# Later modulation rows of an adaLN transformer layer: two rows on TensorE in one step, two rows on VectorE as accumulated products

## The chip, the cores and the metric

The kernel runs on one Trainium2 chip, on all 8 cores. Each core computes two of the sixteen batches with all the weights, and no core talks to another. The metric is the device time of the slowest core, in microseconds (us).

## The reference, cut to what matters

One layer: a modulation of each batch from its vector `c`, attention, then a feed-forward part with routed low-rank experts.

```python
mod = (_silu(L0_c) @ L0_wmod).reshape(16, 6, 1, 256)
sa, ca, ga, sb, cb, gb = (mod[:, 0], ..., mod[:, 5])
ga = (2 * (ga >= 0) - 1) * jnp.maximum(jnp.abs(ga), 0.25)
gb = (2 * (gb >= 0) - 1) * jnp.maximum(jnp.abs(gb), 0.25)
h = _layernorm(x) * (1 + ca) + sa
x = x + ga * attention(h)          # 16 heads of 128, 256 tokens
h = _layernorm(x) * (1 + cb) + sb
x = x + gb * ffn(h)                # two of eight experts per token
```

`silu(c)` has 256 values per batch and each of the six rows has 256. The first layernorm needs `sa` and `ca`; `ga`, `sb`, `cb` and `gb` are needed only after the last head of a batch, and `gb` at the very end.

## The kernel before

Each matrix product in float32 is made of three passes over a high and a low part of its operands (`three_pass`): ScalarE (ACT) rounds to the high part, VectorE (DVE) or GpSimd (POOL) subtracts to get the low part, and TensorE (PE) multiplies. So every product waits for a chain over the other engines. The order on each engine is the order of the code.

Attention runs in 24 steps (`STEPS`). Steps 0 to 7 take one head for both batches; steps 8 to 15 take heads 8 to 15 for batch 0, and steps 16 to 23 the same heads for batch 1. The names that matter:

- `scores(i)` on TensorE writes `ps_s`; `maximum(i)` on VectorE reduces it (`negmax`); ScalarE exponentiates; `weigh_rows(i)` on VectorE writes `wsum`; ScalarE and GpSimd split it (`wsum_hi`, `wsum_lo`); `column_sums(i)` on TensorE uses both.
- `project(i)` on TensorE writes queries and keys (`ps_q`, `ps_k`) for a later step; ScalarE and VectorE split them (`pair_hi`, `pair_lo`).
- `weigh_values(i-2)`, `split_values_lo(i-2)` on VectorE (`values`, `values_lo`), then `project_out(i-2)` on TensorE (`ps_o`).
- GpSimd also splits the weights that stream in (`qk_lo`, `vo_lo`, `early_lo`, `late_lo`).

In a single-batch step VectorE's order is: `weigh_values(i-2)`, `maximum(i)`, `split_pair_lo` of a later step, `split_values_lo(i-2)`, `weigh_rows(i)`.

The modulation: `modulation(0, ...)` on TensorE makes rows `sa` and `ca` at the start, before the first projection. The other four rows are 16 products of a 128x128 float32 weight tile with two columns, in three lots (`MOD_TILES`): four before step 0, eight at the end of step 0, four in step 1. Each such product stands as two instructions in the trace. `copy_modulation` (step 1) copies the result from `ps_o[0]` into `modT` and adds one to `cb`; `gates` (end of step 8, `i == FULL`) makes `ga` and `gb` of it.

At the start `warm_up` has TensorE multiply a tile of ones, 16 times, while the inputs load; then `turn_tokens` transposes the normalised tokens, the first modulation runs, `warm_up(5)` follows, and `project_first` starts.

Of the kernel before, what the change touches and what calls it, by code (L numbers as in the profile page):

```python
# [9 lines left out]
ALU = mybir.AluOpType  # L10
# [4 lines left out]
P = 128  # L15
# [13 lines left out]

MOD_TILES = [range(0, 2), range(2, 6), range(6, 8)]  # L30


SA, CA, GA, SB_, CB, GB = range(6)


# [104 lines left out]
class Memory:  # L140
# [5 lines left out]
    def sb(self, name, shape, dt=F32):  # L146
        return self.ctx.enter_context(self.nc.sbuf_tensor(name, shape, dt))
# [26 lines left out]

def layer_kernel(nc, x_tok, x_chan, c_chan, mod_first, mod_rest, heads, ffn, router_w, out):
    with ExitStack() as ctx:
# [56 lines left out]
        w_first = start.sb("mod_first_sb", [P, KT, 2 * D])  # L233
        w_rest = start.sb("mod_rest_sb", [P, KT, 4 * D])
        start.again()
# [59 lines left out]
        c_chan_loaded = sem("c_chan_loaded")  # L295
        mod_first_loaded, mod_rest_loaded = sem("mod_first_loaded"), sem("mod_rest_loaded")
# [102 lines left out]
        def _(sp):  # L399
# [20 lines left out]
            load_chunk(1)  # L420
            sp.dma_start(w_rest[:], mod_rest).then_inc(mod_rest_loaded, 16)
            load_chunk(2)
            sp.dma_start(x2T[:], x_chan).then_inc(xT_loaded, 16)
            sp.dma_start(wgT[:], router_w).then_inc(wg_loaded, 16)
# [11 lines left out]
        def _(pe):  # L436
# [7 lines left out]
            def modulation(part, w, tiles):  # L444
# [5 lines left out]
                last.then_inc(mod_ready, 1)  # L450

            def turn_tokens():
                pe.wait_ge(ident_ready, 1)
# [77 lines left out]
            def project_out(i):  # L531

                if i == 0:
                    pe.wait_ge(mod_rest_copied, 2)
                pe.wait_ge(values_hi_ready, i + 1)
# [165 lines left out]

            warm_up(16)
            turn_tokens()
            pe.wait_ge(silu_ready_c, 1)
            pe.wait_ge(mod_first_loaded, 16)
# [93 lines left out]
        def _(act):  # L799
# [217 lines left out]
        def _(dve):  # L1017
# [26 lines left out]
            def copy_modulation():  # L1044
                dve.wait_ge(mod_ready, 4)
                rows = modT[:].rearrange("p r k b -> p (r k b)")[:, 2 * KT * NB:]
                nc.vector.tensor_copy(rows, ps_mod[1][:, 0:4 * KT * NB]).then_inc(mod_rest_copied, 1)
                dve.wait_ge(mod_rest_copied, 1)
# [484 lines left out]
```

## Time and profile before

| what | us |
|---|---|
| median of 3 runs (257.1 to 259.07) | 257.25 |
| the profiled execution | 258.23 |
| its span on the slowest core, core 6 | 256.4 |
| its spans on the eight cores | 253.0 to 256.4 |
| of these core 0 (mean granted clock 0.999) | 253.3 |
| TensorE busy on core 6 | 245.1 (96%) |
| VectorE / ScalarE / GpSimd busy | 172.3 / 148.8 / 140.7 |

The span runs from the first to the last instruction of a core. What lies around it (start and end of the program) is in the time and not in the span. The rows further on are of core 6 unless a group names another core.

### The profile page before, as it was taken

What the parts mean: (1) busy time and instruction counts of PE and PEld (TensorE: products, weight loads), DVE (VectorE), ACT (ScalarE), POOL (GpSimd) and SP (SyncE); (2) the same over time, 40 slices, a digit from 0 to 9 for tenths busy, and PEclk for the clock granted to TensorE, in tenths of its full rate; (3) what the DMA queues carried; (4) which work ended last, traced back from release to release, by engine and by line L of the source; (5) the groups of instructions that cost most, each with busy time, mean ns of one, the idle gap of its engine ahead of it and who ended that gap; (6) DMA issues with size and microseconds to landing.
All of it is one profiled execution on the core that took longest, in us unless ns stands there. A gap on an engine that the chain in (4) does not pass through costs nothing. (4 is left out here: it accounts for less than half of the span.)

```text
span 256.4 us, 5358 instructions; the slowest of 8 cores (253.0 to 256.4 us)
## 1 busy us (share of the span) xinstructions
PE 245.1 (96%) x1942; PEld 237.7 (93%) x1942; DVE 172.3 (67%) x391; ACT 148.8 (58%) x395; POOL 140.7 (55%) x152
## 2 busy tenths in 40 slices
PE   7899999999999999999798989999999999999994
PEld 7699999999999999999798879999999899999993
DVE  3444788788788688888967865768747684333374
ACT  2347788888987758768587476353455233222231
POOL 2325588888894636436567545683748834333320
PEclk9959999999999999999999999999999999999999
DMA  6998223344360000220220120001000001000001
GB/s 147 298 309 308 88 87 128 119 165 164 97 226 10 0 0 4 82 84 1 82 84 17 67 82 1 4 19 66 0 3 0 0 3 41 4 0 4 1 0 41
DMA packets 5786, 18.17 MB, mean 71 GB/s; under 512 B 896, under 2 KB 1408, under 8 KB 5632
## 3 DMA queue, kind: packets, MB, share of 16 engines
q1 hardware_dynamic: 5616, 17.84, 21.1%
q8 instruction: 15, 0.25, 0.4%
q14 instruction: 11, 0.09, 0.1%
q10 hardware_dynamic: 144, 0.00, 0.0%
HBM read 17.31 MB, written 0.52 MB: 70 GB/s over the span
## 5 line engine op out<-in xcount | busy, mean ns | idle before, releaser
L1387 POOL TENSOR_TENSOR wsum_lo<-wsum,wsum_hi 128x256 fp32r<-128x256 f32 (+1 forms) x24 | 22.2, 926 | 35.5 <-ACT wsum_hi L860 35.5
L1070 DVE TENSOR_REDUCE negmax<-ps_s 128x2 f32<-128x512 f32 x32 | 22.0, 689 | 17.2 <-PE ps_s L137 17.2
L1378 POOL TENSOR_TENSOR qk_lo<-raw_chunk,qk_hi 128x512 fp32r<-128x512 f32 x16 | 20.7, 1294 | 13.1 <-ACT qk_hi L820 13.1
L1410 POOL TENSOR_TENSOR first_weighted<-glu,weightT 128x256 f32<-128x256 f32 x14 | 10.3, 737 | 31.4 <-DVE glu L1197 31.4
L860 ACT CAST wsum_hi<-wsum 128x256 fp32r<-128x256 f32 (+1 forms) x24 | 11.5, 478 | 24.8 <-DVE wsum L1085 24.8
L843 ACT ACTIVATE probs<-ps_s,negmax 128x256 f32<-128x256 f32 x48 | 22.6, 474 | 2.7 <-DVE negmax L1070 2.6
L1378 POOL TENSOR_TENSOR vo_lo<-raw_chunk,vo_hi 128x512 fp32r<-128x512 f32 x16 | 20.7, 1294 | 5.4 <-ACT vo_hi L820 5.4
L1378 POOL TENSOR_TENSOR late_lo<-raw_chunk,late_hi 128x512 fp32r<-128x512 f32 x16 | 21.8, 1368 | 0.0
L135 PE MATMUL ps_o<-values_hi,vo_hi 128*128 128x256 f32 x64 | 18.7, 291 | 3.0 <-POOL values_lo L1391 3.0
L135 PE MATMUL ps_s<-pair_hi 128*128 128x256 f32 x64 | 18.4, 287 | 0.0
L137 PE MATMUL ps_s<-pair_hi,pair_lo 128*128 128x256 f32 x64 | 18.1, 283 | 0.0
L136 PE MATMUL ps_s<-pair_lo,pair_hi 128*128 128x256 f32 x64 | 18.1, 282 | 0.0
L904 ACT CAST v_hi<-second_weighted 128x256 fp32r<-128x256 f32 x14 | 5.7, 406 | 20.9 <-POOL second_weighted L1410 19.6
L136 PE MATMUL ps_o<-values_lo,vo_hi 128*128 128x256 f32 x64 | 17.8, 278 | 0.0
L137 PE MATMUL ps_o<-values_hi,vo_lo 128*128 128x256 f32 x64 | 17.8, 278 | 0.0
L137 PE MATMUL ps_k<-h_hi,qk_lo 128*128 128x256 f32 x60 | 16.8, 281 | 0.0
L137 PE MATMUL ps_q<-h_hi,qk_lo 128*128 128x256 f32 x60 | 16.8, 280 | 0.0
L136 PE MATMUL ps_k<-h_lo,qk_hi 128*128 128x256 f32 x60 | 16.8, 280 | 0.0
L136 PE MATMUL ps_q<-h_lo,qk_hi 128*128 128x256 f32 x60 | 16.8, 280 | 0.0
L135 PE MATMUL ps_q<-h_hi,qk_hi 128*128 128x256 f32 x60 | 16.8, 279 | 0.0
L135 PE MATMUL ps_k<-h_hi,qk_hi 128*128 128x256 f32 x60 | 16.8, 279 | 0.0
L1202 DVE TENSOR_TENSOR v_lo<-second_weighted,v_hi 128x256 fp32r<-128x256 f32 x14 | 8.6, 617 | 12.0 <-ACT v_hi L904 12.0
(290 smaller groups left out, 1025.2 us busy)
## 6 DMA issues: line engine op xcount, KB each, us to landing
raw_chunk<-heads SPq DMA_DIRECT2D x15, 512.0 KB, 4.7
raw_chunk<-ffn SPq DMA_DIRECT2D x12, 512.0 KB, 3.2
mod_rest_sb<-mod_rest SPq DMA_DIRECT2D x1, 1024.0 KB, 11.7
x_sb<-x_tok SPq DMA_DIRECT2D x2, 256.0 KB, 3.4
mod_first_sb<-mod_first SPq DMA_DIRECT2D x1, 512.0 KB, 6.7
raw_chunk<-heads SPq DMA_DIRECT2D x2, 256.0 KB, 8.7
x2T<-x_chan SPq DMA_DIRECT2D x1, 512.0 KB, 12.8
yT<-y_out SPq DMA_DIRECT2D x4, 128.0 KB, 1.8
```

Source lines behind the costliest of these rows:

```text
L135: nc.tensor.matmul(out, w_hi, x_hi, start=first, stop=False, **kw)
L136: nc.tensor.matmul(out, w_hi, x_lo, start=False, stop=False, **kw)
L137: return nc.tensor.matmul(out, w_lo, x_hi, start=False, stop=last, **kw)
L843: nc.scalar.activation(target, ps_s[j][:, t * S:(t + 1) * S], ACT.Exp, bias=negmax[:, n:n + 1], accum_out=rowsum[:, n:n + 1]).then_inc(pro ...
L860: nc.scalar.copy(wsum_hi[:, columns(i)], flat[:, columns(i)]).then_inc(wsum_hi_ready, 1)
L904: nc.scalar.copy(v_hi[k][(f + b) % 2][:], src[:]).then_inc(v_hi_ready[k], 1)
L1070: nc.vector.tensor_reduce(negmax[:, j * QT:(j + 1) * QT], ps_s[j][:].rearrange("p (q s) -> p q s", q=QT), AX.X, ALU.max, negate=True).then ...
L1202: nc.vector.tensor_tensor(v_lo[k][(f + b) % 2][:], src[:], v_hi[k][(f + b) % 2][:].bitcast(F32), ALU.subtract).then_inc(v_lo_ready[k], 1)
L1378: nc.gpsimd.tensor_tensor(lo, source, hi.bitcast(F32), ALU.subtract).then_inc(w_lo_ready, 1)
L1387: nc.gpsimd.tensor_tensor(wsum_lo[:, columns(i)], flat[:, columns(i)], wsum_hi[:, columns(i)].bitcast(F32), ALU.subtract).then_inc(wsum_lo ...
L1410: nc.gpsimd.tensor_tensor(target[:], glu[k][:], weightT[b][:, k, :], ALU.mult).then_inc(weighted[k], 1)
```

## The change

`MOD_TILES` goes. The weights of the four later rows come as two inputs: `mod_middle` for `ga` and `sb`, laid out as before, and `mod_by_rows` for `cb` and `gb`, transposed, so that a partition holds one output channel's 256 weights. TensorE makes `ga` and `sb` in one lot of eight products at the end of step 0. For `cb` and `gb`, VectorE multiplies the 256 weights of a partition by `silu(c)` of a batch and accumulates the sum into one column of `modT`: eight instructions of 128x256, one at the head of each of steps 8 to 15, between `weigh_values` and `maximum`. For that `silu(c)` must lie along the free dimension in every partition: TensorE spreads it by four transposes of a broadcast column (`spread_silu`) and ScalarE copies the bank to SBUF. `warm_up(16)` becomes `warm_up(10)`, the four transposes, `warm_up(8)`. Adding one to `cb` and `gates` move to the end of step 16. The DMA queue carries `mod_middle` where the whole had been, and `mod_by_rows` one chunk later.

```diff
-            warm_up(16)
+            warm_up(10)
+            pe.wait_ge(silu_ready_c, 1)
+            pe.wait_ge(ident_ready, 1)
+            spread_silu()
+            warm_up(8)
             turn_tokens()
-            pe.wait_ge(silu_ready_c, 1)
...
-            pe.wait_ge(mod_rest_loaded, 16)
-            modulation(1, w_rest, MOD_TILES[0])
...
-                if i < 2:
-                    modulation(1, w_rest, MOD_TILES[i + 1])
+                if i == 0:
+                    pe.wait_ge(mod_middle_loaded, 16)
+                    modulation(1, w_middle, range(2 * KT))
...
+            act.wait_ge(silu_spread, 1)
+            nc.scalar.copy(silu_rows[:].rearrange("p b d -> p (b d)"), ps_k[:]).then_inc(silu_rows_ready, 1)
...
+            def modulation_by_rows(n):
+                row, k, b = BY_ROWS[n]
+                if n == 0:
+                    dve.wait_ge(mod_by_rows_loaded, 16)
+                    dve.wait_ge(silu_rows_ready, 1)
+                at_least(dve, by_rows_ready, n - 1)
+                nc.vector.scalar_tensor_tensor(mod_terms[:, n % 2, :], w_by_rows[:, (row - CB) * KT + k, :], 1.0, silu_rows[:, b, :],
+                                               ALU.mult, ALU.mult, accum_out=modT[:, row, k, b:b + 1]).then_inc(by_rows_ready, 1)
...
+                if FULL <= i < FULL + len(BY_ROWS):
+                    modulation_by_rows(i - FULL)
                 for j in batches(i):
                     maximum(i, j)
...
-                if i == FULL:
+                if i == FULL + len(BY_ROWS):
                     gates()
```

The start of TensorE's program, before: 16 products of ones (`ps_q<-ones`), the tokens' transposes, the first modulation, five more products of ones.

```order
1 L441 MATMUL ps_q<-ones 128x128 x16
2 L457 MATMUL ps_s<-ident,x_sb 128x128 x8
3 L448 MATMUL ps_v<-silu_c,mod_first_sb 128x2 x8
4 L441 MATMUL ps_q<-ones 128x128 x5
5 L470 MATMUL ps_q<-h_hi,qk_hi 128x256
```

The same place now:

```order
1 L443 MATMUL ps_q<-ones 128x128 x10
2 L459 MATMUL ps_k<-ident,silu_c 128x128 x4
3 L443 MATMUL ps_q<-ones 128x128 x8
4 L466 MATMUL ps_s<-ident,x_sb 128x128 x8
5 L450 MATMUL ps_v<-silu_c,mod_first_sb 128x2 x8
6 L443 MATMUL ps_q<-ones 128x128 x5
7 L479 MATMUL ps_q<-h_hi,qk_hi 128x256
```

Two more products of ones and four transposes now stand ahead of the tokens.

VectorE in a single-batch step and the one after it, before (`values` is `weigh_values`, `negmax` is `maximum`):

```order
155 L1092 TENSOR_TENSOR values<-ps_v,colsum 128x256
156 L1070 TENSOR_REDUCE negmax<-ps_s 128x2
157 L1065 SCALAR_TENSOR_TENSOR pair_lo<-ps_q,pair_hi 128x2x256
158 L1096 TENSOR_TENSOR values_lo<-values,values_hi 128x256
159 L1078 RECIPROCAL rinv<-rowsum 128x2
160 L1081 TENSOR_SCALAR half_sum<-probs,rinv 128x256
161 L1085 SCALAR_TENSOR_TENSOR wsum<-probs,rinv,half_sum 128x256
```

Now, in step 15 (`h_32` and `xn` are the names under which `mod_terms` and `silu_rows` appear):

```order
155 L1115 TENSOR_TENSOR values<-ps_v,colsum 128x256
156 L1069 SCALAR_TENSOR_TENSOR h_32,modT<-mod_by_rows_sb,xn 128x256
157 L1093 TENSOR_REDUCE negmax<-ps_s 128x2
158 L1088 SCALAR_TENSOR_TENSOR pair_lo<-ps_q,pair_hi 128x2x256
159 L1119 TENSOR_TENSOR values_lo<-values,values_hi 128x256
160 L1101 RECIPROCAL rinv<-rowsum 128x2
```

One instruction with two inputs in SBUF has come between `values` and `negmax`.

VectorE at the end of step 16 and the head of step 17, now; before, nothing stood between the `wsum` and the `values` here:

```order
169 L1108 SCALAR_TENSOR_TENSOR wsum<-probs,rinv,half_sum 128x256
170 L1074 TENSOR_SCALAR modT<-modT 128x4
171 L1077 TENSOR_SCALAR gate_sign<-modT 128x4
172 L1078 SCALAR_TENSOR_TENSOR gate_abs<-modT 128x4
173 L1077 TENSOR_SCALAR gate_sign<-modT 128x4
174 L1078 SCALAR_TENSOR_TENSOR gate_abs<-modT 128x4
175 L1080 TENSOR_SCALAR gate_abs<-gate_abs 128x8
176 L1083 SCALAR_TENSOR_TENSOR modT<-gate_sign,gate_abs 128x4 x2
177 L1115 TENSOR_TENSOR values<-ps_v,colsum 128x256
178 L1093 TENSOR_REDUCE negmax<-ps_s 128x2
```

The addition to `cb` and the seven instructions of `gates` now stand ahead of `weigh_values(15)` and `maximum(17)`; before, the group stood at the same place one batch earlier, behind step 8.

## Rows read from the trace of the kernel before

**Rows 1.** Cores: span and mean granted TensorE clock.

```profile
core 5: 255.0 us, clock 0.993
core 6: 256.4 us, clock 0.987
```

**Rows 2.** PE timeline of core 5, start: start us, duration us, instructions, idle before.

```profile
8.67 1.92 PE L448 MATMUL ps_v<-silu_c,mod_first_sb 128*128 128x2 f32 x16
10.45 1.36 PE L441 MATMUL ps_q<-ones 128*128 128x128 f32 x10
12.46 0.58 PE L470 MATMUL ps_q<-h_hi,qk_hi 128*128 128x256 f32 x1 [0.65 <-POOL qk_lo L1378]
```

**Rows 3.** PE timeline of core 0, the first projection.

```profile
12.07 0.36 PE L470 MATMUL ps_q<-h_hi,qk_hi 128*128 128x256 f32 x1 [0.23 <-DVE h_hi L1035]
```

**Rows 4.** Windows of core 5: stretch, engines' busy time, PEclk, DMA.

```profile
12.00:14.00 2.00, 1.54 (x7) 1.54 (x8) 1.83 (x4) 1.78 (x4) 0.54 (x2) 0.56 1.01 320
```

**Rows 5.** PE and POOL timelines of core 6, second projection and its weights.

```profile
21.46 0.28 PE L135 MATMUL ps_q<-h_hi,qk_hi 128*128 128x256 f32 x1
19.46 1.28 POOL L1378 TENSOR_TENSOR qk_lo<-raw_chunk,qk_hi 128x512 fp32r<-128x512 f32 x1 [4.02 <-ACT qk_hi L820]
```

**Rows 6.** PE and POOL timelines of core 5, the same place.

```profile
19.81 0.28 PE L135 MATMUL ps_q<-h_hi,qk_hi 128*128 128x256 f32 x1
18.21 1.28 POOL L1378 TENSOR_TENSOR qk_lo<-raw_chunk,qk_hi 128x512 fp32r<-128x512 f32 x1 [3.07 <-ACT qk_hi L820]
```

**Rows 7.** PE and DVE timelines, the lot of step 1 and step 2's scores.

```profile
31.48 0.95 PE L448 MATMUL ps_o<-silu_c,mod_rest_sb 128*128 128x2 f32 x8
32.46 0.39 PE L135 MATMUL ps_s<-pair_hi 128*128 128x256 f32 x1
31.93 0.48 DVE L1085 SCALAR_TENSOR_TENSOR wsum<-probs,rinv,ps_s 128x256 f32<-128x256 f32 x1
32.33 0.68 DVE L1065 SCALAR_TENSOR_TENSOR pair_lo<-ps_k,pair_hi 128x512 fp32r<-128x512 f32 x1
```

**Rows 8.** DVE timeline, step 13, and the values_lo of step 16.

```profile
99.96 0.42 DVE L1092 TENSOR_TENSOR values<-ps_v,colsum 128x256 f32<-128x256 f32 x1
100.83 0.69 DVE L1070 TENSOR_REDUCE negmax<-ps_s 128x2 f32<-128x512 f32 x1 [0.45 <-PE ps_s L137]
...
102.14 0.69 DVE L1096 TENSOR_TENSOR values_lo<-values,values_hi 128x256 fp32r<-128x256 f32 x1
...
113.58 0.42 DVE L1096 TENSOR_TENSOR values_lo<-values,values_hi 128x256 fp32r<-128x256 f32 x1
```

**Rows 9.** POOL and PE timelines, step 13.

```profile
100.55 0.74 POOL L1387 TENSOR_TENSOR wsum_lo<-wsum,wsum_hi 128x256 fp32r<-128x256 f32 x1 [1.86 <-ACT wsum_hi L860]
101.26 1.29 POOL L1378 TENSOR_TENSOR early_lo<-raw_chunk,early_hi 128x512 fp32r<-128x512 f32 x1
103.17 0.28 PE L136 MATMUL ps_o<-values_lo,vo_hi 128*128 128x256 f32 x1
```

**Rows 10.** DVE and POOL timelines in the feed-forward part.

```profile
165.77 0.42 DVE L1202 TENSOR_TENSOR v_lo<-first_weighted,v_hi 128x256 fp32r<-128x256 f32 x1
165.93 0.85 POOL L1410 TENSOR_TENSOR second_weighted<-glu,weightT 128x256 f32<-128x256 f32 x1
```

**Rows 11.** DVE and POOL timelines: the end of gates (step 8); step 17.

```profile
82.52 0.82 DVE L1060 SCALAR_TENSOR_TENSOR modT<-gate_sign,gate_abs 128x4 f32<-128x4 f32 x2
82.51 0.75 POOL L1387 TENSOR_TENSOR wsum_lo<-wsum,wsum_hi 128x256 fp32r<-128x256 f32 x1 [3.01 <-ACT wsum_hi L860]
...
115.23 0.42 DVE L1092 TENSOR_TENSOR values<-ps_v,colsum 128x256 f32<-128x256 f32 x1
116.13 0.69 DVE L1070 TENSOR_REDUCE negmax<-ps_s 128x2 f32<-128x512 f32 x1 [0.48 <-PE ps_s L137]
...
117.42 0.69 DVE L1096 TENSOR_TENSOR values_lo<-values,values_hi 128x256 fp32r<-128x256 f32 x1
115.83 0.74 POOL L1387 TENSOR_TENSOR wsum_lo<-wsum,wsum_hi 128x256 fp32r<-128x256 f32 x1 [2.95 <-ACT wsum_hi L860]
```

More of the change, by code:

```diff
@@ L27 @@
 ROOT_SCALE = DH ** -0.25
-MOD_TILES = [range(0, 2), range(2, 6), range(6, 8)]
 SA, CA, GA, SB_, CB, GB = range(6)
+BY_ROWS = [(row, k, b) for row in (CB, GB) for k in range(KT) for b in range(NB)]
 CHUNK = 1024
@@ L172, in sb, with layer_kernel @@
         return t
-def layer_kernel(nc, x_tok, x_chan, c_chan, mod_first, mod_rest, heads, ffn, router_w, out):
+def layer_kernel(nc, x_tok, x_chan, c_chan, mod_first, mod_middle, mod_by_rows, heads, ffn, router_w, out):
     with ExitStack() as ctx:
@@ L233, in layer_kernel @@
         w_first = start.sb("mod_first_sb", [P, KT, 2 * D])
-        w_rest = start.sb("mod_rest_sb", [P, KT, 4 * D])
+        w_middle, w_by_rows = start.sb("mod_middle_sb", [P, KT, 2 * D]), start.sb("mod_by_rows_sb", [P, 2 * KT, D])
         start.again()
@@ L249, in layer_kernel @@
         h2_lo = [sb(f"h2_lo{r}", [P, KT, S], F32R) for r in range(NB)]
+        silu_rows, mod_terms = xn, h2_32
         stats2, meanvar2 = sb("ln2_stats", [P, QT, 6]), sb("ln2_meanvar", [P, QT, 2])
@@ L295, in layer_kernel @@
         c_chan_loaded = sem("c_chan_loaded")
-        mod_first_loaded, mod_rest_loaded = sem("mod_first_loaded"), sem("mod_rest_loaded")
+        mod_first_loaded, mod_middle_loaded = sem("mod_first_loaded"), sem("mod_middle_loaded")
+        mod_by_rows_loaded = sem("mod_by_rows_loaded")
         first_qk_loaded = sem("first_qk_loaded")
@@ L300, in layer_kernel @@
         silu_ready_c, mod_ready = sem("silu_c_ready"), sem("mod_ready")
+        silu_spread, silu_rows_ready, by_rows_ready = sem("silu_spread"), sem("silu_rows_ready"), sem("by_rows_ready")
         mod_copied, mod_rest_copied = sem("mod_copied"), sem("mod_rest_copied")
@@ L420, in _ @@
             load_chunk(1)
-            sp.dma_start(w_rest[:], mod_rest).then_inc(mod_rest_loaded, 16)
+            sp.dma_start(w_middle[:], mod_middle).then_inc(mod_middle_loaded, 16)
             load_chunk(2)
+            sp.dma_start(w_by_rows[:], mod_by_rows).then_inc(mod_by_rows_loaded, 16)
             sp.dma_start(x2T[:], x_chan).then_inc(xT_loaded, 16)
@@ L450, in modulation, with spread_silu @@
                 last.then_inc(mod_ready, 1)
+            def spread_silu():
+                for b in range(NB):
+                    for k in range(KT):
+                        at = b * D + k * P
+                        last = nc.tensor.transpose(ps_k[:, at:at + P], silu_c[:, k, b:b + 1].broadcast_to([P, P]), ident[:])
+                last.then_inc(silu_spread, 1)
             def turn_tokens():
-                pe.wait_ge(ident_ready, 1)
                 for t in range(NB * QT):
@@ L533, in project_out @@
                 if i == 0:
-                    pe.wait_ge(mod_rest_copied, 2)
+                    pe.wait_ge(mod_rest_copied, 1)
                 pe.wait_ge(values_hi_ready, i + 1)
@@ L1044, in copy_modulation, with gates @@
             def copy_modulation():
[L1045 to L1048, printed above, removed]
+                dve.wait_ge(mod_ready, 2)
+                rows = modT[:].rearrange("p r k b -> p (r k b)")[:, 2 * KT * NB:4 * KT * NB]
+                nc.vector.tensor_copy(rows, ps_mod[1][:, 0:2 * KT * NB]).then_inc(mod_rest_copied, 1)
+            def modulation_by_rows(n):
[6 more added lines that the diff above has]
+                                               ALU.mult, ALU.mult, accum_out=modT[:, row, k, b:b + 1]).then_inc(by_rows_ready, 1)
+            def gates():
+                dve.wait_ge(by_rows_ready, len(BY_ROWS))
                 nc.vector.tensor_scalar(modT[:, CB], modT[:, CB], 1.0, None, ALU.add).then_inc(mod_rest_copied, 1)
-            def gates():
                 dve.wait_ge(mod_rest_copied, 2)
@@ L1479, in build_program @@
     shapes = dict(x_tok=[P, NB * QT, D], x_chan=[P, KT, TOK], c_chan=[P, KT, NB], mod_first=[P, KT, 2 * D],
-                  mod_rest=[P, KT, 4 * D], heads=[HEADS, P, CHUNK], ffn=[FFN_CHUNKS, P, CHUNK], router_w=[P, KT, EXPERTS])
+                  mod_middle=[P, KT, 2 * D], mod_by_rows=[P, 2 * KT, D], heads=[HEADS, P, CHUNK], ffn=[FFN_CHUNKS, P, CHUNK], router_w=[P, KT, EXPERTS])
     ins = {name: nc.dram_tensor(name, shape, F32, kind="ExternalInput").ap() for name, shape in shapes.items()}
@@ L1514 @@
         mod_first=tiles(wmod[:, 0:2 * D]),
-        mod_rest=tiles(wmod[:, 2 * D:]),
+        mod_middle=tiles(wmod[:, 2 * D:4 * D]), mod_by_rows=tiles(wmod[:, 4 * D:].T),
     )
```

## The prediction

> **What bounds the kernel now.** I read the page first (engine shares), then the cores, then the chain of waits and the timelines around each edited place. TensorE is busy 96% of the span, so work taken off it looks like time won. The cores show where a second sum hides: the slowest, core 6, took 256.4 us at a mean granted clock of 0.987 and core 5 255.0 us at 0.993 [rows 1], while the cores whose clock stayed full took about 253. On core 5 the granted clock falls in the stretch from 12 us, to a mean of 0.56 there (between the levels of 2.4 and 1.2 GHz) [rows 4]. Ahead of it TensorE did the narrow products of the first modulation, five products of ones, and then idled 0.65 us before the first projection [rows 2]. On core 0, which kept the clock (0.999 over its span of 253.3), that idle was 0.23 us [rows 3].
>
> The profiled execution took 258.23 us, 1.8 more than its slowest span. The median, 257.25, is 1 us less; with the same 1.8 around it the slowest span of such an execution is 255.4, like core 5's. So I take core 5's terms for the median, and core 6's for the profiled execution.
>
> **What leaves TensorE.** A modulation product is two passes; 16 passes stand from 8.67 to 10.45, 0.111 us each [rows 2]. The lot before step 0 and the one in step 1 are eight passes each, 0.89 us; together 1.8 us would go. How much of it is on the path?
>
> The lot before step 0. Behind it come step 0's first scores and then the projection of head 1, which needs GpSimd's `qk_lo`. On core 6 that projection starts at 21.46; without the lot TensorE gets there at 20.57, but `qk_lo` is finished at 19.46 + 1.28 = 20.74, with some 0.05 to notice it 20.79 [rows 5]. Gain 0.67. On core 5 the projection starts at 19.81, `qk_lo` ends at 18.21 + 1.28 = 19.49, so 19.54: gain 0.27 [rows 6]. The split follows `project_first`, which the lot doesn't delay, so nothing moves it earlier.
>
> The lot in step 1. It is issued at 31.48 and step 2's scores start at 32.46, 0.98 later, though eight passes need 0.89: they already wait a little. What for is `wsum` of step 1, 31.93 + 0.48 = 32.41 [rows 7]. That `wsum` comes at the end of a chain over VectorE and ScalarE (maximum, exponentials, splits) that begins at step 0's second scores and has no modulation product in it. So this lot is hidden: without it TensorE stands idle from 31.48 to 32.46 instead. Gain 0. The next late thing is that same `wsum`. The bound from the other side is the whole 0.89.
>
> The eight products in step 0 keep place and size; their result is copied from a bank of the same name, half as long, and the copy no longer adds to `cb` there (under 0.2 us of VectorE, which the wait above may turn into nothing). Early gain: 0.27 (core 5), 0.67 (core 6); 1.8 at most.
>
> **What the start adds.** Two more products of ones (four passes) and four transposes (one pass each): 8 x 0.111 = 0.89 us ahead of the tokens' transposes. On core 0 the first projection waits for `h_hi`, that is, for the modulation behind those transposes [rows 3]; it moves by the whole 0.89, but that core has over 1.5 us to spare against core 5 in this execution. On core 5 the first projection waits for `qk_lo` [rows 2], whose weights come by DMA, and the modulation had waited from the end of the transposes to 8.67; it moves by some 0.25, under that cover: cost 0 to 0.1. Without the cover it would be 0.25. ScalarE's extra copy of 128x512 lies in its wait for the first weights: 0. The DMAs: what stands ahead of the first heads is no more than before and chunk 2 gets 512 KB less ahead of it, while what follows has the same bytes ahead: 0.
>
> **What VectorE adds in steps 8 to 15.** The nearest row for a product of 128x256 on two inputs is `wsum`: 0.48 us long, the next instruction 0.40 behind its start, so 0.08 before its end [rows 7]. Eight of them are 3.2 us. In step 13 `values` starts at 99.96 and lasts 0.42, which frees the engine at 100.30, and `negmax` starts at 100.83, after 0.45 us of idleness waiting for the scores [rows 8]. So the product runs from 100.30 to 100.70 and `negmax` isn't late, by 0.13. That would be the whole story, but for GpSimd.
>
> TensorE's `project_out` has no slack here: its pass on `values_lo` starts at 103.17 [rows 9], 0.34 after `values_lo` ends (102.14 + 0.69 = 102.83) [rows 8]. And `values_lo` takes 0.69 there but 0.42 in step 16, where GpSimd splits no weights [rows 8]: in step 13 GpSimd's `early_lo` runs until 101.26 + 1.29 = 102.55, and `values_lo` ends 0.28 behind it [rows 8, 9]. It waits for GpSimd's instruction to finish. The reverse is seen too: GpSimd's `second_weighted`, begun at 165.93 while VectorE was in a two-input instruction from 165.77, took 0.85 [rows 10] against 0.74 for the same size [rows 9], which puts the release at 166.04, 0.27 after the VectorE start, 0.15 before its end.
>
> The new product has two SBUF inputs. It holds GpSimd from 100.30 to about 100.30 + 0.48 - 0.15 = 100.63; `wsum_lo` wants to start at 100.55 [rows 9]: 0.08 late. `early_lo` follows it directly, `values_lo` follows that, then `weigh_rows` and the next `wsum`, whose split is GpSimd's next instruction. That ring closes without TensorE, and TensorE waits at its end, so each delay is paid. It has five turns with a weight split behind `wsum_lo` (steps 10, 12 to 15); from the same reading of each step, 0.08 to 0.17. Sum: 0.5. In steps 8, 9 and 11 there is slack: 0. Bounds: 0 if the product doesn't hold GpSimd, and 1.5 if GpSimd wins (a rival, below). (The Trainium skill, SBUF — State Buffer, section "SBUF: two separate sides", speaks against the change here: VectorE with two SBUF inputs and GpSimd share a port pair, and the one that starts first keeps it for the whole instruction. The trace agrees that one blocks the other, but shows the release 0.15 us before the recorded end; by the rule taken to the recorded end GpSimd would be 0.23 us late in step 13 and not 0.08, five turns about 1.2, and the forecast 258.7.) What an accumulator's output costs on VectorE no row shows; I take 0, at most 0.1 a step, since `negmax` has 0.13.
>
> **What moves with `gates`.** Behind step 8 its last pair took 0.82 us where the work is tiny, because GpSimd's `wsum_lo` started at 82.51 and ran until 83.26 [rows 11]. Nothing is won there: `negmax` of step 9 still waits for its scores afterwards. Behind step 16 the same meeting occurs: `wsum_lo` runs from 115.83 to 116.57 [rows 11], the gates' pair waits for its end, and `values`, which had started at 115.23, starts at about 116.65. Then 0.34 to `negmax`: 117.0 instead of 116.13. With 0.6 each for it and `pair_lo` (the 0.69 less the overlap), `values_lo` starts at 118.2; GpSimd is free by then, so it takes 0.42 and ends at 118.6, against 117.42 + 0.69 = 118.11. TensorE waits for that, so: +0.5, with 0 to 0.9 as bounds (0.87 is the whole delay of `negmax`). One batch earlier a batch's last steps weren't next to it, and the slack was there.
>
> **The sum.** For the median: -0.27 + 0.05 + 0.5 + 0.5 = +0.8: 257.25 + 0.8 = 258.0 us. For the profiled execution, 258.23 - 0.67 + 1.0 = 258.6.
>
> **Rivals.**
> 1. *What is removed is won.* The ring in steps 10 to 15 gives way, `gates` fits, and the early chain shifts: -1.8 at best, 255.5; with half of the costs 256.3. For it: 96% busy. Against: `wsum` at 32.41. Chance 0.12.
> 2. *GpSimd wins the meeting.* If the product starts more than 0.25 us later than I reckon (100.55 against 100.30), it waits for `wsum_lo` until 101.29 and ends 0.28 later. `negmax` then starts at 101.5, `values_lo` at 102.7, ending at 103.1, 0.3 late; five turns are 1.5 instead of 0.5: 259.0. If the accumulator's output comes on top with 0.1 to 0.2 in each of eight steps, 260. For it: it decides at 0.25 us. Against: nothing stands between `values` and the product. Chance 0.18, a third of it over 259.8.
> 3. *The clock.* The start now keeps TensorE at work longer, and the idleness before the first projection shrinks on cores like 5 and 6 (0.65 and more, less 0.25). If no core drops to 1.2 GHz, the slowest is one like core 0: 253.3 + 0.89 - 0.27 + 1.0 = 254.9, with 1.8 around it 256.7. Against: the narrow products and some idleness stay as they were. Chance 0.2.
>
> The forecast keeps 0.5 (257.4 to 258.7). The range goes from 256.5 to 259.4: it leaves out the better part of rival 1 and the worst of 2. A measurement of this kernel can tell about 1% (2.6 us) from no change: faster than 254.7 needs more than rival 1 (0.03), slower than 259.8 the worst of rival 2 (0.06), and 0.91 lies within.
>
> **What the profile after would show.** Step 1: TensorE idle about 1 us before step 2's scores. Before the second projection, a wait for `qk_lo`. In steps 10 and 12 to 15 `wsum_lo` slightly longer than 0.74. In step 17 a wait of `project_out` of about 0.5. The forecast is wrong if step 2's scores start 0.9 earlier relative to step 0's, if the product's row is much over 0.5 us, or if the cores' clocks show another number of drops.

## The result, and the profile after

| | before | after |
|---|---|---|
| median of 20 runs beside each other | 257.05 us | 258.66 us |
| ratio, with its 95% interval | | 1.0047 [1.0028, 1.0066] |
| profiled execution | 258.23 us | 258.31 us |
| spans of its eight cores | 253.0 to 256.4 | 254.6 to 256.5 |
| the same on core 0, full clock in both | 253.3 | 256.3 |

The medians are over all runs; the ratios, and the counts of cores below, leave out a few disturbed ones. The changed kernel is 0.5% slower by the ratio; the two medians lie 1.6 us apart (forecast 258.0, range 256.5 to 259.4). The two profiled executions differ by 0.08 us, and yet a core that kept its clock in both lost 3.0 us. So two things happened, and the slowest core shows only their difference. The busy times of core 5 after the change, and three lines of the cores' view:

```profile
PE 243.4 (95%) x1934; PEld 235.3 (92%) x1934; DVE 175.9 (69%) x407; ACT 149.6 (58%) x396; POOL 141.2 (55%) x152
```

```profile
core 2: 254.9 us, clock 1.000
core 3: 254.6 us, clock 1.000
core 5: 256.5 us, clock 0.999
```

No core dropped its clock in this execution ([rows 1] had 0.993 and 0.987). **The start**, PE timeline of core 5, and the window that answers to [rows 4]:

```profile
9.59 1.85 PE L450 MATMUL ps_v<-silu_c,mod_first_sb 128*128 128x2 f32 x16
11.30 1.36 PE L443 MATMUL ps_q<-ones 128*128 128x128 f32 x10
12.89 0.36 PE L479 MATMUL ps_q<-h_hi,qk_hi 128*128 128x256 f32 x1 [0.23 <-DVE h_hi L1048]
```

```profile
12.00:14.00 2.00, 1.77 (x15) 1.61 (x15) 1.84 (x5) 1.99 (x5) 0.01 (x1) 1.00 0.99 326
```

The granted clock of 12 to 14 us is 1.00 (2.4 GHz) where it had a mean of 0.56, and the idle ahead of the first projection is 0.23 us instead of 0.65.

**Where TensorE's products were taken away**, core 5, PE, POOL and DVE timelines (second projection; scores of step 2):

```profile
18.80 0.38 PE L133 MATMUL ps_q<-h_hi,qk_hi 128*128 128x256 f32 x1 [0.47 <-POOL qk_lo L1403]
17.46 1.28 POOL L1403 TENSOR_TENSOR qk_lo<-raw_chunk,qk_hi 128x512 fp32r<-128x512 f32 x1 [1.80 <-ACT qk_hi L831]
...
29.90 0.39 PE L133 MATMUL ps_s<-pair_hi 128*128 128x256 f32 x1 [0.82 <-DVE wsum L1108]
29.37 0.48 DVE L1108 SCALAR_TENSOR_TENSOR wsum<-probs,rinv,ps_s 128x256 f32<-128x256 f32 x1
```

Each lot has a wait in its place: one for `qk_lo`, where [rows 5, 6] had none, and one for `wsum` (compare [rows 7]). **Step 14**, core 5, DVE and POOL timelines (compare step 13 in [rows 8, 9]; step 13 itself looks the same now):

```profile
101.48 0.42 DVE L1115 TENSOR_TENSOR values<-ps_v,colsum 128x256 f32<-128x256 f32 x1
101.81 0.41 DVE L1069 SCALAR_TENSOR_TENSOR h<-mod_by_rows_sb,xn 128x256 f32<-128x256 f32 x1
102.16 0.08 DVE L1069 DVE_READ_ACCUMULATOR h<-mod_by_rows_sb,xn 128x1 f32 x1
102.33 0.69 DVE L1093 TENSOR_REDUCE negmax<-ps_s 128x2 f32<-128x512 f32 x1
102.08 0.75 POOL L1412 TENSOR_TENSOR wsum_lo<-wsum,wsum_hi 128x256 fp32r<-128x256 f32 x1 [1.86 <-ACT wsum_hi L871]
```

The product takes 0.41 us and reading its accumulator starts 0.35 behind it; it is 0.27 us ahead of `wsum_lo`, which takes 0.75 us and so is not held up. In steps 10 and 12 the product comes later, and there `wsum_lo` pays. Step 12, core 5:

```profile
94.09 0.41 DVE L1069 SCALAR_TENSOR_TENSOR h<-mod_by_rows_sb,xn 128x256 f32<-128x256 f32 x1
94.24 0.86 POOL L1412 TENSOR_TENSOR wsum_lo<-wsum,wsum_hi 128x256 fp32r<-128x256 f32 x1 [2.95 <-ACT wsum_hi L871]
```

Here it is only 0.15 us ahead, and `wsum_lo` takes 0.11 us more. **The end of step 16**, core 5, DVE, POOL and PE timelines:

```profile
112.93 0.16 DVE L1074 TENSOR_SCALAR modT<-modT 128x4 f32<-128x4 f32 x1
113.13 0.17 DVE L1077 TENSOR_SCALAR gate_sign<-modT 128x4 f32<-128x4 f32 x1
...
113.54 0.75 DVE L1080 TENSOR_SCALAR gate_abs<-gate_abs 128x8 f32<-128x8 f32 x1
114.32 1.28 DVE L1083 SCALAR_TENSOR_TENSOR modT<-gate_sign,gate_abs 128x4 f32<-128x4 f32 x2
115.53 0.41 DVE L1115 TENSOR_TENSOR values<-ps_v,colsum 128x256 f32<-128x256 f32 x1
...
113.53 0.73 POOL L1412 TENSOR_TENSOR wsum_lo<-wsum,wsum_hi 128x256 fp32r<-128x256 f32 x1 [2.96 <-ACT wsum_hi L871]
114.23 1.29 POOL L1403 TENSOR_TENSOR late_lo<-raw_chunk,late_hi 128x512 fp32r<-128x512 f32 x1
...
115.99 0.39 PE L133 MATMUL ps_v<-h_hi,vo_hi 128*128 128x256 f32 x1 [0.55 <-DVE values L1115]
117.61 0.35 PE L133 MATMUL ps_o<-values_hi,vo_hi 128*128 128x256 f32 x1 [0.64 <-DVE values_lo L1119]
```

And on core 2:

```profile
113.60 0.17 DVE L1080 TENSOR_SCALAR gate_abs<-gate_abs 128x8 f32<-128x8 f32 x1
113.81 0.66 DVE L1083 SCALAR_TENSOR_TENSOR modT<-gate_sign,gate_abs 128x4 f32<-128x4 f32 x2
...
113.60 0.78 POOL L1412 TENSOR_TENSOR wsum_lo<-wsum,wsum_hi 128x256 fp32r<-128x256 f32 x1 [2.97 <-ACT wsum_hi L871]
...
116.48 0.36 PE L133 MATMUL ps_o<-values_hi,vo_hi 128*128 128x256 f32 x1 [0.27 <-DVE values_lo L1119]
```

This is the loss. On core 5 an operation on eight columns comes 0.01 us behind `wsum_lo` and takes 0.75 us instead of 0.17; it ends so late that the last pair (0.24 without a wait) comes behind `late_lo` and takes 1.28. On core 2 both start at 113.60, VectorE gets through, and only the pair waits. Six cores went the first way, cores 2 and 3 the second. In the unrounded times of the trace VectorE starts behind `wsum_lo` on all eight: by 4 and 6 ns on cores 3 and 2, by 7 to 13 ns on the six that wait.

### The profile page after: what moved, and what is told of

It is laid out like the page before. It is cut to its first block, busy times and chain, and to the rows that moved or that the text cites. A ratio compares the mean times of both kernels' runs of the same rounds, so it can differ in the third digit from the quotient of the medians.

```text
span 256.5 us, 5360 instructions; the slowest of 8 cores (254.6 to 256.5 us)
## 1 busy us (share of the span) xinstructions
PE 243.5 (95%) x1934; PEld 235.5 (92%) x1934; DVE 175.9 (69%) x407; ACT 149.3 (58%) x396; POOL 141.3 (55%) x152
## 4 chain that ended last, share of the span: by engine, by line
PE 65%; POOL 12%; DVE 10%; issue 9%; ACT 2%; POOLq 0%; DVEq 0%; ACTq 0%
POOL late_lo L1403 4%; PE ps_q L133 4%; PE ps_o L133 4%; PE ps_s L133 4%; PE ps_s L135 4%; PE ps_q L135 4%; PE ps_q L134 4%; PE ps_s L134 4%; PE ps_o L135 3%; PE ps_o L134 3%; PE ps_v L133 3%; PE ps_k L133 3%; PE ps_k L134 3%; PE ps_k L135 3%; PE ps_v L135 3%
## 5 line engine op out<-in xcount | busy, mean ns | idle before, releaser
L1412 POOL TENSOR_TENSOR wsum_lo<-wsum,wsum_hi 128x256 fp32r<-128x256 f32 (+1 forms) x24 | 22.8, 952 | 37.0 <-ACT wsum_hi L871 37.0
L133 PEld LDWEIGHTS ps_o<-values_hi,vo_hi 128*128 128x128 f32 x64 | 12.0, 187 | 5.6 <-issue 4.9
```

Source lines behind the costliest of these rows:

```text
L133: nc.tensor.matmul(out, w_hi, x_hi, start=first, stop=False, **kw)
L1412: nc.gpsimd.tensor_tensor(wsum_lo[:, columns(i)], flat[:, columns(i)], wsum_hi[:, columns(i)].bitcast(F32), ALU.subtract).then_inc(wsum_lo ...
```

## The experiments

Two measures serve below. *Steps*: from the PE timeline, the start of the first pass of a step's scores, as differences, on a core that kept its clock. From 9 on, the numbers of the scores in the tables, in the texts that follow them and in the expectations are one too low: "9 to 12" runs from the scores of step 10 to those of step 13, "16 to 17" from those of step 17 to those of step 18, and "scores 22 to end" from those of step 23. The gates at the end of step 16 on VectorE stand just ahead of what TensorE needs for the scores of step 18, so it is in "16 to 17" that their cost shows. Single instructions are named by their true step. The first projection differs by 1.4 us between the cores of one execution (11.71 to 13.14 in the gates-late kernel), so the start is not judged from it. *Full-clock cores*: over all executions of a kernel, the median span of the cores with a mean clock of 0.996 or more, and what share of the cores was below that ("low"), with the kernel before beside it in the same session. Products twice was executed once and late chunk in 17 twice, so these two have no ratio, and only their steps are read.

| kernel (core) | projection 1 to scores 0 | 0 to 1 | 9 to 12 | 12 to 13 | 16 to 17 | 17 to 18 | scores 22 to end |
|---|---|---|---|---|---|---|---|
| before (0) | 5.37 | 6.02 | 11.31 | 3.84 | 3.82 | 4.19 | 113.44 |
| after (0) | 4.57 | 6.67 | 11.53 | 3.88 | 5.49 | 4.45 | 113.48 |
| after (2) | 4.57 | 6.68 | 11.55 | 3.89 | 4.29 | 4.44 | 113.34 |
| gates late (0) | 5.30 | 6.02 | 11.30 | 4.20 | 4.23 | 4.47 | 113.22 |
| gates split (0) | 4.58 | 6.65 | 11.45 | 3.87 | 3.83 | 4.21 | 114.78 |
| start alone (0) | 5.38 | 6.02 | 11.31 | 3.87 | 3.82 | 4.24 | 113.30 |
| two lots less (0) | 4.57 | 6.67 | 11.32 | 3.87 | 3.82 | 4.23 | 113.26 |
| GB in the idle place (0) | 4.57 | 6.70 | 11.44 | 3.87 | 3.82 | 4.20 | 113.34 |
| early cast (0) | 4.56 | 5.93 | 11.44 | 3.88 | 3.83 | 4.22 | 113.35 |
| products twice (2) | 4.57 | 6.66 | 12.69 | 4.36 | 3.82 | 4.20 | 113.37 |
| late chunk in 17 (2) | 4.57 | 6.67 | 11.56 | 3.83 | 4.44 | 4.46 | 113.46 |
| warm-up of 20 (0) | 5.37 | 6.02 | 11.32 | 3.86 | 3.82 | 4.20 | 113.21 |
| short start (0) | 4.50 | 5.93 | 11.45 | 3.88 | 3.83 | 4.21 | 113.31 |
| cast alone (2) | 5.38 | 6.02 | 11.33 | 3.85 | 3.83 | 4.22 | 113.24 |
| add behind (0) | 4.49 | 6.67 | 11.55 | 3.88 | 5.41 | 4.45 | 114.03 |

| kernel | ratio to before [95%] | full-clock cores, us (before) | low cores (before) |
|---|---|---|---|
| after | 1.0047 [1.0028, 1.0066] | 255.9 | 19% |
| gates late | 1.0018 [0.9988, 1.0049] | 254.4 (253.5) | 39% (38%) |
| gates split | 1.003 [1.0008, 1.0053] | 255.6 (253.5) | 18% (38%) |
| start alone | 0.9988 [0.9961, 1.0016] | 254.0 (253.5) | 25% (38%) |
| two lots less | 0.9998 [0.9966, 1.003] | 253.4 (253.5) | 35% (38%) |
| GB in the idle place | 0.9987 [0.9962, 1.0012] | 254.2 (253.5) | 26% (37%) |
| early cast | 0.9949 [0.9925, 0.9972] | 253.5 (253.5) | 30% (37%) |
| warm-up of 20 | 1.0008 [0.9981, 1.0035] | 254.1 (253.5) | 27% (37%) |
| cast alone | 0.999 [0.996, 1.002] | 253.9 (253.8) | 49% (53%) |
| short start | 0.9938 [0.9912, 0.9964] | 252.9 (253.8) | 30% (53%) |
| add behind | 1.0073 [1.0046, 1.0101] | 256.4 (253.4) | 16% (37%) |

### Gates late: the kernel before, its gates at the end of step 16

```diff
-                if i == FULL:
+                if i == FULL + 8:
                     gates()
```

> The kernel before with one edit: gates stands at the end of step 16 and not of step 8. Theory (the place of gates is what the change costs): in the changed kernel step 16 to step 17 took 5.48 us between scores on six cores and 4.29 on two, against 3.82 before, so here the same, and the time is 1.5 to 2 us longer (ratio 1.006 to 1.008). My forecast had put 0.5 us on it. Rival (the accumulated products cost it): no difference over 0.2 us.

Measured: 16 to 17 +0.41 (not the +1.66 of my theory) and 17 to 18 +0.28, 0.7 us on all eight cores. Another +0.36 came from 12 to 13, where nothing was moved. The ratio's interval includes 1. DVE and POOL timelines, core 5:

```profile
112.93 0.17 DVE L1057 TENSOR_SCALAR gate_abs<-gate_abs 128x8 f32<-128x8 f32 x1
113.14 0.82 DVE L1060 SCALAR_TENSOR_TENSOR modT<-gate_sign,gate_abs 128x4 f32<-128x4 f32 x2
...
113.13 0.73 POOL L1387 TENSOR_TENSOR wsum_lo<-wsum,wsum_hi 128x256 fp32r<-128x256 f32 x1 [2.97 <-ACT wsum_hi L860]
```

Here there is no add of `cb` ahead of the gates. The first operation gets through and the pair alone waits, the meeting of [rows 11]. So the late place costs 0.7, and what the changed kernel pays above it, 1.2 us, comes from something that stands in it and not here.

### Gates split

```diff
+                if i == FULL:
+                    gate(0, GA)
                 if i == FULL + len(BY_ROWS):
-                    gates()
+                    add_one()
...
             mask_a(0, 3)
+            gate(1, GB)
```

> The changed kernel with gates taken apart: the gate of ga at the end of step 8, as before; adding one to cb alone at the end of step 16; the gate of gb after the attention part. Theory: the 1.9 us between step 16 and 18 go, and the time is 0.0 to 0.8 us under the kernel before (ratio 0.997 to 1.000). Rival (a small instruction there is late behind GpSimd in any case, so the addition to cb alone keeps the wait): ratio still 1.003 or more.

Measured: both steps are back (3.83, 4.21), so the add of `cb` alone costs nothing there. But the tail is 1.3 us longer, and the ratio is not below 1. GB's gate moved the cost. DVE, POOL and PE timelines, core 5:

```profile
154.17 1.27 DVE L1077 TENSOR_SCALAR gate_abs<-gate_abs 128x4 f32<-128x4 f32 x1
155.48 1.20 DVE L1079 SCALAR_TENSOR_TENSOR modT<-gate_sign,gate_abs 128x4 f32<-128x4 f32 x1
...
154.13 2.52 POOL L1430 TENSOR_TENSOR a_lo<-a_masked,a_hi 128x512 fp32r<-128x512 f32 x2 [4.49 <-ACT a_hi L903]
...
157.85 0.39 PE L133 MATMUL ps_k<-a_hi,early_hi 128*128 128x256 f32 x1 [1.25 <-DVE glu L1219]
```

### Start alone: the kernel before with the changed kernel's start (spread and copy too)

> The kernel before with the start of the changed one alone: 10 products of ones, the four transposes of the spread silu(c), 8 products of ones, and ScalarE's copy of 128x512; the modulation, products and gates stay. Theory A (cover and clock): cores at full clock start the first projection up to 0.89 us later, but cores that drop to the lower clock for 1.5 us of time become rare, and the slowest core is 0.3 to 1 us faster: ratio 0.996 to 0.999. Theory B (the start is only added time): ratio 1.002 to 1.0035 and the clocks of the cores as before.

Measured: +0.5 us on full-clock cores, the steps as before, and no cost in the time: theory B's 1.002 lies outside the interval, and a gain as in theory A is not clear of zero. The median of the slowest core went from 255.5 to 255.0, while fewer cores were low.

### Two lots less

```diff
-MOD_TILES = [range(0, 2), range(2, 6), range(6, 8)]
+MOD_TILES = [[], range(0, 4), []]
...
```

The rows `cb` and `gb` are not made; they take the values of `ga` and `sb`.

> The kernel before without the modulation products before step 0 and in step 1; the eight of step 0 stay. It leaves out rows cb and gb, which take the values of ga and sb. Theory (the lots are hidden behind the split of the weights and behind wsum): TensorE idles 1 us before step 2's scores and 0.6 before step 0's second head, and the time is 0.2 to 0.7 us shorter (ratio 0.997 to 0.999). Rival (what leaves TensorE is won): 1.8 us shorter, ratio 0.993.

Measured: to scores 0, 0.80 us less; 0 to 1, 0.65 more; 1 to 2, 5.78 against 5.77. Of 1.8 us taken off TensorE 0.15 is won in the steps; the ratio is too wide to tell that from nothing.

### GB's gate in an idle place, and the early cast on top of it

```diff
                     split_v_lo(b, f - 1, 0)
+                    if b == 0 and f == 2:
+                        gate(1, GB)
...
```

> The changed kernel with its gates split in three: the gate of GA at the end of step 8, as before the change; the CB add alone at the end of step 16; the gate of GB in the FFN of the first batch, behind the third tile's v_lo, where the VectorE of the changed kernel stood idle for 2.68 us (165.72 to 168.40 on core 5). In the run with the gate of GB behind the masks (behind mask_a(0, 3)) steps 16 to 17 and 17 to 18 had lost their 1.66 and 0.26 us, and the tail was 1.3 to 1.5 us longer. Theory (the gates' small operations cost what they wait for beside GpSimd, and only where TensorE is behind them): the tail returns to 113.3 to 113.6 us, step 16 to 17 stays at 3.82, and the spans of full-clock cores are 253.9 to 254.7 (median of 255.9 in the changed kernel, 255.6 with the gate behind the masks, 253.5 before), ratio to before 0.997 to 1.002. Rival (whoever does the four small operations late pays for them, wherever they stand): the tail stays over 114.5 us and the ratio at 1.003 or more.

Measured: tail 113.34, full-clock cores 254.2, ratio 0.9987. DVE and POOL timelines, core 5:

```profile
163.83 0.71 DVE L1074 TENSOR_SCALAR gate_sign<-modT 128x4 f32<-128x4 f32 x1
...
164.64 0.72 DVE L1077 TENSOR_SCALAR gate_abs<-gate_abs 128x4 f32<-128x4 f32 x1
165.39 1.22 DVE L1079 SCALAR_TENSOR_TENSOR modT<-gate_sign,gate_abs 128x4 f32<-128x4 f32 x1
...
165.30 1.29 POOL L1412 TENSOR_TENSOR h_lo<-h,h_hi 128x512 fp32r<-128x512 f32 x1
```

The operations wait just as long as in the run before, 2.8 us for four of them, but in a stretch in which VectorE had nothing to do. The wait costs only where something is queued behind it.

```diff
             split_hi(("vo", 0))
+            split_hi(("qk", 1))
             split_pair_hi(0, 0)
             split_pair_hi(0, 1)
-            split_hi(("qk", 1))
```

> The kernel of the run beside it (gates split, GB in the idle place) with one more edit: ScalarE casts qk_hi of head 1 ahead of the pairs of step 0 instead of behind them. In the changed kernel that cast runs at 16.88 us (core 0), GpSimd's qk_lo behind it at 17.58 to 18.86, and TensorE waits for it with the second projection; ScalarE is idle for 1.49 us before the pairs and GpSimd for 1.79 us before qk_lo. Theory (the removed passes gained nothing because the second projection came to wait for this split): step 0 to 1 falls from 6.66 to 6.0 or 6.1 us, and all later starts come 0.6 us earlier; ratio 0.995 to 1.000, 0.6 us under the run beside it. Rival (another wait is just behind: the load of head 1, the second wait for wsum): step 0 to 1 falls by less than 0.3 us, or it falls and step 1 to 2 grows by as much.

Measured: 0 to 1 fell from 6.70 to 5.93 and nothing later gave it back: 256.11 us against 257.28, ratio 0.9949, faster than both kernels. ACT, POOL and PE timelines, core 0:

```profile
14.70 0.63 ACT L831 CAST qk_hi<-raw_chunk 128x512 fp32r<-128x512 f32 x1
16.14 1.30 POOL L1408 TENSOR_TENSOR qk_lo<-raw_chunk,qk_hi 128x512 fp32r<-128x512 f32 x1
18.66 0.28 PE L133 MATMUL ps_q<-h_hi,qk_hi 128*128 128x256 f32 x1
```

### Cast alone: the same edit in the kernel before

> The kernel before, all six rows on TensorE, with the cast of qk_hi of head 1 ahead of the pairs of step 0, the edit that took 0.73 us out of step 0 to 1 (6.67 to 5.93) where the passes had been taken away. Theory (before the change the lot ahead of step 0 hid that split, so TensorE didn't wait for it by more than a tenth): step 0 to 1 goes from 6.02 to 5.9 us at the least, spans of full-clock cores within 0.2 us of 253.5, ratio 0.998 to 1.001; the gain of the cast and that of the change are won only together. Rival (the cast would have paid in the kernel before as well): step 0 to 1 falls below 5.6 us, ratio 0.997 or less.

Measured: 0 to 1 stays 6.02, ratio 0.999. The lot ahead of step 0 had hidden this split; only with the lot gone is there something to win.

### Warm-up of 20 in the kernel before; short start

```diff
-            warm_up(16)
+            warm_up(20)
```

> The kernel before with warm_up(20) in place of warm_up(16), so 40 passes ahead of the token transposes in place of 32, as many as the changed kernel has with its spread; nothing else. Of the cores of undisturbed executions 37% showed a mean clock under 0.996 with the old start (152 of 408) and 21% with the new one (66 of 320); the spans of such cores are 1.5 us over the others. Theory (it is the longer unbroken row of passes that keeps the clock, not anything of the spread itself): the share falls to 15 to 27%, the full-clock cores' spans rise by 0.5 to 0.9 us from 253.5, and the median stays within 0.3% of before, ratio 0.998 to 1.002. Rival (the share hangs on something else of the new start, or on chance): it stays at 33 to 42%, and the median rises by the 0.8 us of the eight passes, ratio 1.003.

Measured: +0.6 us on full-clock cores, low cores 27%, the upper end of the theory's range, and no difference in the time.

```diff
             spread_silu()
-            warm_up(8)
+            warm_up(4)
```

(in the early-cast kernel)

> The kernel of the split gates and the early cast (median 256.11 us, ratio 0.9949), with warm_up(4) behind the spread in place of warm_up(8): 32 passes ahead of the token transposes, as many as before the change, the four of the spread among them. Theory: the full-clock cores gain the 0.6 to 0.8 us by which the first projection had come later (spans of 252.7 to 252.9 in the median, from 253.5), but more cores drop their clock (30 to 42% in place of 25%), which sets the slowest core, so the median is within 0.5 us of 256.1: ratio 0.992 to 0.997. Rival (the share of dropping cores does not hang on the start's length): 255.3 us, ratio 0.992 or less.

Measured: full-clock cores 252.9 with 253.8 beside it, 30% low with 53% beside it, 256.52 us against 258.12, ratio 0.9938. It has as many passes at the start as the kernel before and still fewer low cores, and the full-clock cores gained as forecast. So the number of passes alone does not set the share, and what does stays open.

### Products twice

> The kernel with the split gates (first of this call) with every row product issued twice, the second time into a tile and sums that nobody reads. Each adds 0.34 us of VectorE to one of the steps 8 to 15. With the products once, steps 9 to 12 take 11.45 us in all (11.31 without any) and steps 13 to 16 11.48 to 11.51 (11.45 to 11.49), so eight products cost 0.15 to 0.2 us. Theory (VectorE has slack of about one product in a step, and the cost is what GpSimd's start is put back by): the second product costs more than the first, 0.2 to 0.35 us in the steps where it exceeds the slack, 9 to 16 in all 0.8 to 2.5 us over the run beside it. Rival (they lie beside TensorE's work wherever they are): under 0.4 us more in all.

Measured, on core 2: steps 2 to 9 +2.3 us (58.38 against 56.11 in the kernel with GB's gate in the idle place), 9 to 12 +1.26, 12 to 13 +0.48, 13 to 16 +1.09 (12.56 against 11.47), 5.1 in all. From 9 to 16 that is 2.8, above my theory's 2.5, and the 2.3 of steps 8 and 9 it didn't have. DVE and POOL timelines, core 2 (step 9, then step 11):

```profile
82.29 1.50 DVE L1072 SCALAR_TENSOR_TENSOR twice<-mod_by_rows_sb,xn 128x256 f32<-128x256 f32 x1
...
92.40 0.41 DVE L1070 SCALAR_TENSOR_TENSOR h<-mod_by_rows_sb,xn 128x256 f32<-128x256 f32 x1
...
92.74 0.95 DVE L1072 SCALAR_TENSOR_TENSOR twice<-mod_by_rows_sb,xn 128x256 f32<-128x256 f32 x1
92.56 0.85 POOL L1420 TENSOR_TENSOR wsum_lo<-wsum,wsum_hi 128x256 fp32r<-128x256 f32 x1 [1.86 <-ACT wsum_hi L872]
```

The first product is ahead of `wsum_lo` and takes 0.41; the second, 0.18 behind its start, takes 0.95, and in step 9, behind a weight split, 1.50. I had priced the second by its length and slack, and not by the meeting.

### Late chunk in step 17, and the add behind the gates

```diff
-                     11: "f2", 13: "f3", 16: "l0", 18: "l1", 20: "l2", 22: "l3"}.items():
+                     11: "f2", 13: "f3", 17: "l0", 18: "l1", 20: "l2", 22: "l3"}.items():
```

> The changed kernel, gates whole at the end of step 16 as it has them, with one entry of its table of loads moved: the chunk whose split stands in GpSimd's step 16 (late_lo, 1.28 us) comes in step 17 instead, and what hangs on it a step later. In the changed kernel the gates' first small operation with one SBUF source took 0.75 us beside wsum_lo and the first of the last pair 1.21 us beside late_lo, and step 16 to 17 took 5.48 us on six cores and 4.29 us on two. Theory (the gates pay for what GpSimd has in hand; with late_lo gone from there only wsum_lo is left to meet): step 16 to 17 takes 4.0 to 4.6 us on all eight cores; steps 17 to 22, which get the split, take up to 0.5 us more in all. Rival (the eight-odd small operations cost by their number and place on VectorE, whatever GpSimd does): 5.48 us on most cores still.

Measured: 16 to 17 4.41 to 4.45 on all eight cores. DVE and POOL timelines, core 5:

```profile
113.67 0.76 DVE L1080 TENSOR_SCALAR gate_abs<-gate_abs 128x8 f32<-128x8 f32 x1
114.46 0.24 DVE L1083 SCALAR_TENSOR_TENSOR modT<-gate_sign,gate_abs 128x4 f32<-128x4 f32 x2
...
113.66 0.74 POOL L1412 TENSOR_TENSOR wsum_lo<-wsum,wsum_hi 128x256 fp32r<-128x256 f32 x1 [3.00 <-ACT wsum_hi L871]
```

With the same instructions on VectorE and GpSimd's split gone, the pair takes 0.24 and not 1.28: it is GpSimd that is paid for. The split isn't free elsewhere: 18 to 19 grew by 1.3 us (6.75 against 5.45 on core 5), where at most 0.5 had been expected, since now two `late_lo` stand ahead of GpSimd's `values_lo`, for which TensorE waits.

```diff
             def gates():
-                nc.vector.tensor_scalar(modT[:, CB], modT[:, CB], 1.0, None, ALU.add)...
...
+                nc.vector.tensor_scalar(modT[:, CB], modT[:, CB], 1.0, None, ALU.add)...
```

> The changed kernel with one instruction moved: the CB add stands behind the eight small gate operations at the end of step 16 instead of ahead of them, and modulate2 waits for it. In the changed kernel the add starts at 112.93 us (core 5) and the gates at 113.13, 0.20 later, and the operation on both rows (L1080) reaches VectorE at 113.54, 0.01 us after GpSimd's wsum_lo, and takes 0.75 us; in the kernel before with its gates put late, and no add, that operation starts 0.20 us ahead of wsum_lo, takes 0.17, and only the last pair waits. Theory (the add's 0.20 us decides which of the two starts first): L1080 takes 0.17 us on all eight cores, the last pair about 0.8, the add behind it 0.1 to 0.2 more without meeting late_lo, step 16 to 17 takes 4.2 to 4.4 us on all eight cores, and the full-clock cores' spans are 254.9 to 255.3 us in the median, from 255.9; ratio 1.001 to 1.004. Rival (the operations behind wsum_lo meet late_lo whichever is first, since the add is then behind): step 16 to 17 stays over 5 us.

Measured: the rival. 16 to 17 is 5.39 to 5.41 on all eight cores, ratio 1.0073. DVE and POOL timelines, core 5:

```profile
112.98 0.17 DVE L1079 TENSOR_SCALAR gate_abs<-gate_abs 128x8 f32<-128x8 f32 x1
113.19 0.82 DVE L1082 SCALAR_TENSOR_TENSOR modT<-gate_sign,gate_abs 128x4 f32<-128x4 f32 x2
113.93 1.26 DVE L1083 TENSOR_SCALAR modT<-modT 128x4 f32<-128x4 f32 x1
...
113.87 1.29 POOL L1403 TENSOR_TENSOR late_lo<-raw_chunk,late_hi 128x512 fp32r<-128x512 f32 x1
```

The first two parts of my theory held (0.17, 0.82; the gates are seven operations, not eight), the third did not: the add itself, on four columns, now waits for `late_lo`. Against the gates-late kernel this one has a single operation more in this place, and takes 1.2 us more from 16 to 17 (5.41 against 4.23). One meeting fits there, not two.

## Why the prediction was right in its time, and where it was wrong

The time lay in the range, 0.7 us over the forecast, with one term far off and another case than the likeliest partly come true.

*What leaves TensorE.* Right. Gain 0.27 was forecast for the lot before step 0, 0 for the one in step 1; the steps give 0.15 and 0. "Nothing moves it earlier" held only for the code as it stood: the early cast moved the split and won 0.7.

*The start.* 0.89 was forecast for cores at full clock and 0.05 for the slower ones. Start alone gave +0.5 on the first and nothing clear in the time.

*The products.* +0.5 was forecast; 9 to 16 grew by 0.3 in the changed kernel (0.22, 0.04 and 0.03) and by 0.2 with the gates split. The cost is not spread over five turns as I had reckoned: 0.1 us each came in steps 10 and 12, where the product is 0.15 to 0.18 us ahead of `wsum_lo`, and next to nothing in 13 to 15, where it is 0.27 ahead. There I had given the product `wsum`'s 0.48 us, and it took 0.41; the 0.07 less is nearly the whole 0.08 by which `wsum_lo` was to be late. With the gates split the product of step 12 is 0.27 ahead as well and that 0.1 is gone, which is the difference between the two kernels. The accumulator's output costs no wait. Rival 2, GpSimd winning the meeting, occurred on cores 2 and 3 in step 9 (the product took 0.97 and 1.01 us), where there is slack and it cost nothing; its mechanism is what the second products show. (The Trainium skill, SBUF — State Buffer, section "SBUF: two separate sides", gives whoever starts first the shared pair for the whole instruction. Priced to the recorded end, that was 1.2 us for this term. The trace shows 0.3.)

*Gates: the step that failed.* "The same meeting occurs: `wsum_lo` runs ..., the gates' pair waits for its end", +0.5 with 0.9 at most. Measured: 1.9 us on six cores (1.66 and 0.26) and 0.7 on two. The gates-late kernel is the case I had reckoned, 0.7. What I left out is the add of `cb`, whose move I had read and not priced, and the 0.20 us by which it puts the gates back: then the operation ahead of the pair meets `wsum_lo`, and the pair meets the split behind it. Nor had I read a row for what GpSimd has behind `wsum_lo` in that step. Late chunk in 17 shows the second half (without the split the pair takes 0.24), and add behind the first: with the add gone from ahead, the operation on eight columns starts 0.20 ahead of `wsum_lo` and takes 0.17. I had looked for the meeting only among operations with two SBUF inputs; the add and the operation on eight columns have one. (The Trainium skill, SBUF — State Buffer, section "Who interferes with whom", counts `tensor_scalar` among the operations that can take the shared pair, in its faster modes, and says that the one that comes second "fully blocks". The trace agrees, down to four columns: 0.16 us of work took 1.26.)

*The clock.* Rival 3 had 0.2. Its condition, no core low, came in 5 of 17 executions, the profiled one among them; its time, 256.7, did not, since these five took 258.1 to 258.4 us. The sign that I had named, another number of drops, did show. Over all 17, 19% of the cores were low (no clocks of the kernel before were recorded beside them; it had 37 to 38% in three later sessions and 53% in one). The slowest core of before was mostly a low one, in the next session median 255.5 us where full-clock cores took 253.5. After, the slowest core's median is 256.8 with 255.9 for those at full clock. So full-clock cores lost 2.4 us (0.5 start, -0.1 lots, 0.3 products, 0.7 to 1.9 gates) and the slowest core only 1.3. With the gates term 1.4 too small on most cores and about 1 us given back by the clock, the forecast of +0.8 missed the 1.6 between the medians by 0.8 only. That it came so near is luck: two errors of about one size went opposite ways.

## What to carry to other kernels

Price every instruction that moves with an edit, small ones too, at what it can meet: where GpSimd splits back to back, one VectorE operation of 0.16 us cost 1.2, and four such operations cost nothing in a stretch where VectorE has no queue behind it. Work taken off a busy engine is won only when the next late thing is moved as well: the lots alone gave 0.15 of 1.8 us, the cast alone 0, both together 0.9. Compare cores at one clock before comparing slowest cores.

## What the runs showed of the hardware that was not expected

- A few ns in the order of two engines' starts decide 1.2 us (4 and 6 ns behind, VectorE got through; 7 to 13 ns behind, it waited), and the eight cores of one execution can fall on both sides.
- A `TENSOR_SCALAR` of 128x4 or 128x8 with one SBUF input waits for GpSimd to its end just as a large operation does (0.75, 1.26, 1.27 us instead of 0.17), and the wait stands in its own duration and not as idleness ahead of it.
- Accumulating into a column costs a row of its own, 0.08 us, with the product itself at 0.41 to 0.42 where it met nothing.
- In the gates-late kernel VectorE stood idle for 0.47 us between `half_sum` and `wsum` of step 12 on all eight cores, with 12 to 13 at 4.20 to 4.24. No wait accounts for it. On every core a load of 8192 B on the instruction queue q14 starts 0.65 to 0.69 us behind that `wsum`; in the kernel before it stands 2.7 us ahead of it. In the changed kernel the same load starts 0.57 us behind the `values` of step 12 on core 5, which stands 0.51 behind `wsum` there instead of 0.41. So the loading of code, whose place moves with the edits, may be the cause of both; nothing shows that the queue serves VectorE, no run tests it, and the cause stays open.
- The share of low cores of the kernel before was 37 to 38% in three sessions, on two chips, and 53% in a fourth, on a third chip. Whether the chip sets it was not tested.
